# Norms and projections of x moved into the first half of a graph kernel's look

## The chip, the cores and the metric

The kernel runs on one core of one Trainium2 chip. The metric is the device time of one execution in microseconds, lower is better.

## The reference

Four graph layers on x (4096 x 256, float32) and a sparse adjacency matrix adj (4096 x 4096, int32, symmetric, with the diagonal; about 9 ones in a row). Each layer adds to x an attention over the neighbours of a normed x:

```
h = maximum(layernorm(x), 0)
x = x + GNN_l(h, adj)
GNN_0: Wh = (h @ W) in 4 heads; e = leaky_relu(s_i + s_j, 0.2) where adj, else -inf; elu(softmax(e) @ Wh)
GNN_1: one head, slope 0.01; h @ W + softmax(e) @ h
GNN_2: 4 heads with biases; softmax(e) @ x'
GNN_3: scaled dot product attention with q, k, v, masked by adj
```

## The kernel before

The kernel first looks at the whole adjacency matrix and makes from it, for each node, a list of at most 24 neighbours. Then each layer gathers the table rows of the neighbours by indirect DMA (GpSimd) and works on 32 tiles of 128 nodes, sorted by degree. Only the first phase, the look, is touched by the change. Every later step waits for it: the nodes' ranks (`vec_rank`, lines 1088 to 1108) release GpSimd's sends of x, projected rows and lists to their ranked places (`gp_send`), and the layers begin behind these.

The look goes over 32 pieces, q = 0 to 31, four to a strip s = q // 4. A piece is 1024 rows by 512 columns of adj, on the chip 128 partitions x 8 x 512 int32, 2.1 MB. Five engines work on it, each through its own program in order, held together by semaphores:

- SP (`sp_look`) requests the pieces. There are four buffers, so piece q is requested when conversion q-4 has ended (line 607). It also requests the x tiles, four at a time: group 0 at the start, group g = q // 4 + 1 ahead of piece q at q = 2, 6, ..., 26 (lines 603 to 605).
- ScalarE (`act_look`) converts a piece to fp8 (line 785) into one of two buffers. Between conversions it copies the strip's counts and words out of PSUM (`act_keys`), takes the square root for the norm, and does its part of the first layer's rows: `act_hidden2` (norm and relu of two tiles), `act_turned2` (copy of their transposes from bank 6 to hT) and `act_rows2` (copy of two projected rows from bank 7 and the DMA of both to the table of layer 0). One pair of tiles takes two pieces: at odd q come the rows of pair m-1 and the hidden of pair m = q // 2, at even q the hT copy.
- TensorE (`pe_look`) multiplies the piece by powers of two (32 small matmuls, line 1428; "pile" below), and at odd q transposes the pair (`pe_hidden2`, line 1460), at even q projects the pair before (`pe_project2`, line 1470). At the first piece of a strip four matmuls (line 1424) start the sums anew; they wait for the keys of the strip before.
- VectorE (`vec_look`) does, for each strip, the statistics and the scale of four tiles (`vec_norm4`), and then for the strip before: words (line 1067, 1069), decode and pick (lines 1078 to 1165). After strip 4's pick comes `vec_bound` (lines 1172 to 1182). Behind the last strip's counts come the degrees, `hot` (line 1096), four matmuls of TensorE (lines 1446, 1448) and the scan (line 1098) that begins the ranks.

Both tiles of a pair share the one projection bank, so the second projection waits until the first row is copied (`e.wait_ge(self.tabbed, t)`). After q = 19 ScalarE and TensorE also work out a bound from the weights of layer 3 (lines 799 to 804, 1435 to 1440). Behind the last piece the last pair is still to be turned, projected and copied (lines 806, 807 and 1441).

Of the kernel before, what the change touches and what calls it, by code (L numbers as in the profile page):

```python
# [13 lines left out]
P = 128  # L14
N = 4096
D = 256
T = N // P
SLOTS = 24
# [431 lines left out]
class Sparse:  # L450
# [6 lines left out]
    def __init__(self, nc, ctx, io, ps):  # L457
# [42 lines left out]
        with ExitStack() as own:  # L500
            s2 = lambda n, s, d=F32: sb(n, s, d, own)
            self.pay = s2("pay_t", [P, T, PAY])
            self.adj = s2("adj", [P, 4, 8, 512], I32)
            self.a8 = s2("a8", [P, 2, 8, 512], FP8)
            self.bits_f, self.bits_i = s2("bits_f", [P, 8]), s2("bits_i", [P, 8], I32)
            self.bits = s2("bits", [P, 9], BF16)
            self.wrow_f, self.wrow = s2("wrow_f", [1, T, 9]), s2("wrow", [1, 9 * T], BF16)
            self.keys, self.piles = s2("keys", [P, 2, 4, 256]), s2("piles", [P, 2, 4, T])
            self.w24, self.lst = s2("w24", [P, 4, SLOTS]), s2("lst", [P, 4, SLOTS])
            self.wi, self.wf, self.base = s2("wi", [P, 96], I32), s2("wf", [P, 96]), s2("base", [P, 96])  # L510
            self.rest, self.flat = s2("rest", [P, 96]), s2("flat", [P, 4, SLOTS])
            self.top, self.exp = s2("top", [P, 4, DEEP, SLOTS]), s2("exp", [P, 4, DEEP, SLOTS], I32)
            self.cand, self.st4 = s2("cand", [P, 4, DEEP * SLOTS]), s2("st4", [P, 48])
            self.deg, self.most, self.fits = s2("deg", [P, T]), s2("most", [P, SLOTS - 1]), s2("fits", [P, SLOTS - 1])
            self.ramp, self.hot = s2("ramp", [P, SLOTS, T]), s2("hot", [P, SLOTS, T], BF16)
            self.below, self.incl = s2("below", [P, P], BF16), s2("incl", [P, SLOTS, T])
            self.rank_f, self.rank_i = s2("rank_f", [P, T]), s2("rank_i", [P, T], I32)
# [79 lines left out]
    def sp_look(self, e):  # L597
        io = self.io
        x = io["x"].rearrange("(t p) d -> p t d", p=P)
        self.sp_dma(e, self.pay[:, 0:4, 0:D], x[:, 0:4, :], self.x_in[0])  # L600
        self.sp_weights(e, LAYERS[0])
        for q in range(32):
            if q % 4 == 2 and q < 30:
                g = q // 4 + 1
                self.sp_dma(e, self.pay[:, 4 * g:4 * g + 4, 0:D], x[:, 4 * g:4 * g + 4, :], self.x_in[g])
            if q >= 4:
                e.wait_ge(self.conv, q - 3)
            s, r = q // 4, q % 4
            self.sp_dma(e, self.adj[:, r], io["adj"].rearrange("(b p) n -> p b n", p=P)[
                :, 8 * r:8 * r + 8, 512 * s:512 * s + 512], self.adj_in[r])  # L610
            if q == 4:
                for j, n in enumerate("qk"):
                    a = GW + D * j
                    self.sp_dma(e, self.wx[0][:, :, a:a + D], io["W" + n].rearrange("(k p) n -> p k n", p=P), self.gw_in)
                    self.sp_dma(e, self.bx[0][0:1, a:a + D], io["b" + n].unsqueeze(0), self.gw_in)
                e.wait_ge(self.w_ok, 1)
                self.sp_weights(e, LAYERS[1])
                e.wait_ge(self.made, 14)
                for L in LAYERS:
                    self.sp_dma(e, self.tab_d[L.n][N:N + 1, :], self.past[0:1, 0:L.row], self.past_out)  # L620
        e.wait_ge(self.ranked, 2)
        self.sp_dma(e, self.tab_d[0][0:N, D + 4:D + 5].rearrange("(t p) o -> p (t o)", p=P), self.rank_f[:], self.rank_out)
        e.wait_ge(self.flagged, 1)
        self.sp_dma(e, self.flag_d, self.flag_i(), self.flag)
# [145 lines left out]
    def act_look(self, e):  # L770
        e.wait_ge(self.made, 3)
        e.activation(self.onesb[:], self.ones[:], ACT.Copy).then_inc(self.copied)
        e.wait_ge(self.shifted_w, 1)
        e.activation(self.bits[:, 0:8], self.bits_i[:].bitcast(F32), ACT.Copy).then_inc(self.copied)
        e.activation(self.bits[:, 8:9], self.ones[:, 0:1], ACT.Copy).then_inc(self.copied)
        e.wait_ge(self.made, 8)
        e.activation(self.wrow[:], self.wrow_f[:].rearrange("p r w -> p (r w)"), ACT.Copy).then_inc(self.copied)
        e.wait_ge(self.made, 10)
        e.activation(self.below[:], self.incl[:].rearrange("p d t -> p (d t)")[:, P:2 * P], ACT.Copy).then_inc(self.copied)
        for q in range(32):  # L780
            s, r, m = q // 4, q % 4, q // 2
            e.wait_ge(self.adj_in[r], 16 * (s + 1))
            if q >= 2:
                e.wait_ge(self.piled, q - 1)
            e.activation(self.a8[:, q % 2], self.adj[:, r], ACT.Copy, saturate=False).then_inc(self.conv)  # L785
            if r == 0:
                if s:
                    self.act_keys(e, s - 1)
                e.wait_ge(self.var_ok, s + 1)
                e.activation(self.st4[:, 36:40], self.st4[:, 32:36], ACT.Sqrt).then_inc(self.rooted)  # L790
                if m:
                    self.act_turned2(e, m - 1)
            elif r == 2:
                self.act_turned2(e, m - 1)
            else:
                if m:
                    self.act_rows2(e, m - 1)
                self.act_hidden2(e, m)
            if q == 19:
                w = self.wx[0][:, :, GW:GW + 2 * D]  # L800
                e.wait_ge(self.gw_in, 64)
                e.activation(w, w, ACT.Square).then_inc(self.squared)
                e.wait_ge(self.normsq, 1)
                e.activation(w[0:1, 0, :], self.bank(5)[0:1, :], ACT.Sqrt, scale=256.0).then_inc(self.rooted_w)
        self.act_keys(e, 7)
        self.act_turned2(e, 15)
        self.act_rows2(e, 15)

    def act_keys(self, e, s):

# [7 lines left out]

    def act_hidden2(self, e, m):

        st = self.st4
        e.wait_ge(self.normed, m // 2 + 1)
        e.wait_ge(self.turned, m)
        for j in range(2):
            t = 2 * m + j
            e.activation(self.hb[:, j, :], self.pay[:, t, 0:D], ACT.Relu, bias=st[:, 44 + t % 4:45 + t % 4],
                         scale=st[:, 40 + t % 4:41 + t % 4]).then_inc(self.hidden)
# [7 lines left out]
    def act_rows2(self, e, m):  # L835

        for t in (2 * m, 2 * m + 1):
            e.wait_ge(self.projected, t + 1)
            e.activation(self.pay[:, t, D:2 * D + 8], self.bank(7, 0, D + 8), ACT.Copy).then_inc(self.tabbed)  # L839
        e.wait_ge(self.tabbed, 2 * m + 2)  # L840
        e.dma_start(self.tab_d[0][0:N, :].rearrange("(t p) d -> p t d", p=P)[:, 2 * m:2 * m + 2, 0:D + 4],
                    self.pay[:, 2 * m:2 * m + 2, D:2 * D + 4], allow_slow_non_contiguous=True).then_inc(self.tab0_out, 16)
# [175 lines left out]
    def vec_look(self, e):  # L1018
# [3 lines left out]
        e.tensor_scalar(self.bits_i[:], self.bits_i[:], 23, None, ALU.logical_shift_left).then_inc(self.shifted_w)  # L1022
        self.vec_weights(e, LAYERS[0])
        for s in range(9):
            if s < 8:
                self.vec_norm4(e, s)
            if s == 8:
                self.vec_degrees(e, 7)
                self.vec_rank(e)
            if s:  # L1030
                self.vec_words(e, s - 1)
                self.vec_decode(e, s - 1)
                self.vec_pick(e, s - 1)
            if s == 5:
                self.vec_bound(e)
        self.vec_decide(e)

    def vec_norm4(self, e, s):

        st, vs = self.st4, self.vs  # L1040
        mv = st[:, 24:32].rearrange("p (j s) -> p j s", j=4)
        e.wait_ge(self.x_in[s], 16)
        e.wait_ge(self.hidden, 4 * s)
        for j in range(4):
            e.bn_stats(st[:, 6 * j:6 * j + 6], self.pay[:, 4 * s + j, 0:D]).then_inc(self.v)
            vs.up()
# [3 lines left out]
            vs.up()  # L1050
        e.wait_ge(self.v, vs.n)
        e.tensor_scalar(st[:, 32:36], mv[:, :, 1], EPS, None, ALU.add).then_inc(self.var_ok)
        e.wait_ge(self.rooted, s + 1)
        e.reciprocal(st[:, 40:44], st[:, 36:40]).then_inc(self.v)
        e.wait_ge(self.v, vs.up())
# [360 lines left out]
    def pe_look(self, e):  # L1416
        e.wait_ge(self.copied, 5)
        for q in range(32):
            s, r, m = q // 4, q % 4, q // 2
            e.wait_ge(self.conv, q + 1)  # L1420
            if r == 0:
                e.wait_ge(self.keyed, 2 * s)
# [5 lines left out]
                    x = e.matmul(self.bank(j, a, 9), self.a8[:, q % 2, b, P * j:P * j + P], self.bits[:], start=False,  # L1428
                                 stop=(8 * r + b == T - 1))
            x.then_inc(self.piled)  # L1430
            if r % 2:
                self.pe_hidden2(e, m)
            elif m:
                self.pe_project2(e, m - 1)
            if q == 19:
                w = self.wx[0][:, :, GW:GW + 2 * D]
                e.wait_ge(self.squared, 1)
                for c in range(2):
                    x = e.matmul(self.bank(5)[0:1, :], self.ones[:, 0:1], w[:, c, :], start=(c == 0), stop=(c == 1))
                x.then_inc(self.normsq)  # L1440
        self.pe_project2(e, 15)
        hot = self.hot[:].rearrange("p d t -> p (d t)")
        e.wait_ge(self.keyed, 16)
        e.wait_ge(self.hot_ok, 1)
# [18 lines left out]
    def pe_project2(self, e, m):  # L1463
# [1 line left out]
        e.wait_ge(self.hT_ok, m + 1)  # L1465
        e.wait_ge(self.w_ok, 1)
        for t in (2 * m, 2 * m + 1):
            e.wait_ge(self.tabbed, t)
            for k in range(2):
                x = e.matmul(self.bank(7, 0, cols), self.hT[:, t % 2, k, :], self.wx[0][:, k, 0:cols], start=(k == 0),  # L1470
                             stop=(k == 1))
            x.then_inc(self.projected)

# [176 lines left out]
```

## Time and profile before

| | us |
|---|---|
| median of 3 runs (2140.11 to 2146.01) | 2145.96 |
| the profiled execution | 2140.11 |
| its span | 2138.4 |
| VectorE busy in the span | 1493.9 (70%) |
| GpSimd busy | 1119.9 (52%) |
| ScalarE busy | 646.0 (30%) |
| TensorE busy | 528.7 (25%) |

The profile is of one execution. The busy shares are means over the look and the four layers. Times of rows are in microseconds from the start of the span; engines are PE (TensorE matmul), PEld (its weight loads), DVE (VectorE), ACT (ScalarE), POOL (GpSimd) and SP. "L785" is line 785. PEclk is the granted clock of TensorE, where 1.00 is 2.4 GHz and 0.50 is 1.2 GHz. An fp32 matmul stands in the trace as two records. The look reaches from 0 to 238 us.

### The profile page before, as it was taken

To read this page: it belongs to the slowest core of one execution; us is meant where nothing else is said; L and a number is where in the kernel's file an instruction comes from. 1 tells how busy PE (TensorE), PEld (TensorE's weight loads), DVE (VectorE), ACT (ScalarE), POOL (GpSimd) and SP (SyncE) were. 2 spreads that over 40 slices of the span, in tenths; PEclk is the share of its full clock that TensorE was granted. 3 is DMA by queue.
4 is the path that set the end of the run, shared out by engine and by line. 5 is a ranking of instruction groups with operands and counts; after the bars stand their busy time and mean duration, and the time that the engine had idled before them with its cause. 6 is when DMAs were issued, how large, how long until landed. Compare 5 with 4: busy or idle time off the path is not lost.

```text
span 2138.4 us, 11407 instructions
## 1 busy us (share of the span) xinstructions
PE 528.7 (25%) x2092; PEld 267.7 (13%) x2092; DVE 1493.9 (70%) x2390; ACT 646.0 (30%) x2067; POOL 1119.9 (52%) x1201
## 2 busy tenths in 40 slices
PE   3565201111222222233224224255353000000000
PEld 2334100101111111111112011121121000000000
DVE  3778736758778647588678367696584596888777
ACT  5777212223233311121122113133133222333233
POOL 0000467556565177476670765666542575665762
PEclk9755555555555555555555556666566555555555
DMA  9998495334344254344441544454343675665761
GB/s 359 388 384 306 123 235 124 97 101 108 94 114 107 66 122 128 83 131 111 108 131 36 127 123 112 125 144 136 106 115 127 164 225 173 187 192 169 224 193 48
DMA packets 171383, 328.56 MB, mean 154 GB/s; under 512 B 40094, under 2 KB 83111, under 8 KB 171304
## 3 DMA queue, kind: packets, MB, share of 16 engines
q0 software_dynamic: 65920, 197.88, 34.6%
q1 hardware_dynamic: 82600, 104.48, 14.8%
q10 hardware_dynamic: 22784, 25.40, 3.4%
q14 instruction: 60, 0.49, 0.1%
q8 instruction: 19, 0.31, 0.1%
HBM read 288.94 MB, written 38.72 MB: 153 GB/s over the span
## 4 chain that ended last, share of the span: by engine, by line
DVE 44%; issue 27%; another core or an unknown queue 9%; ACT 8%; PE 5%; DMA 3%; POOL 3%; ACTq 1%; SPq 1%; DVEq 0%; POOLq 0%
DVE s_y L1329 15%; DVE s_sc L1247 4%; DVE s_ring L1245 4%; DVE s_ring L1313 3%; DVE s_y L1341 3%; POOL s_ring L739 2%; ACT s_a L785 2%; PE ps L1470 2%; DMA s_adj<-in_adj_dram 2%; DVE s_xs L1362 2%; DVE ps L1338 1%; DVE s_stat L1010 1%; DVE ps L1266 1%; ACT s_pr L910 1%
## 5 line engine op out<-in xcount | busy, mean ns | idle before, releaser
L739 POOL DMA_INDIRECT s_ring<-s_tab,s_idx x1104 | 1052.1, 953 | 735.3 <-issue 361.2
L1329 DVE TENSOR_REDUCE s_y<-s_ring 128x256 f32<-128x2304 f32 (+4 forms) x96 | 429.4, 4473 | 0.1
L1313 DVE TENSOR_TENSOR s_ring<-s_ring,ps 128x2304 f32<-128x2304 f32 (+4 forms) x96 | 260.9, 2717 | 16.2 <-DVE ps L1266 8.6
L910 ACT ACTIVATE s_pr<-s_sc,s_least 128x9 f32<-128x9 f32 (+12 forms) x416 | 124.0, 301 | 327.2 <-issue 181.9
L1509 PE MATMUL ps<-s_wx,s_hT 128*128 128x258 f32 (+1 forms) x256 | 134.8, 682 | 139.8 <-issue 79.0
L1258 DVE RECIPROCAL s_total<-s_total 128x4 f32<-128x4 f32 (+1 forms) x128 | 21.8, 170 | 209.2 <-remote 84.2
L1501 PE MATMUL ps<-s_wx,s_hT 128*128 128x512 f32 x128 | 109.9, 1009 | 196.3 <-issue 128.9
L728 POOL DMA_INDIRECT s_pay<-s_pay_t,s_rank_i x32 | 31.4, 981 | 241.9 <-DVE s_rank_i L1108 232.4
L930 ACT ACTIVATE s_ring<-s_ring,s_pr 128x64 f32<-128x64 f32 x384 | 98.9, 335 | 148.9 <-issue 95.4
L785 ACT ACTIVATE s_a<-s_adj 128x4096 fp8e4<-128x4096 int32 x32 | 115.4, 3607 | 16.2 <-DMA s_adj<-in_adj_dram 16.2
L848 ACT ACTIVATE s_stat<-s_stat 128x1 f32<-128x1 f32 x96 | 28.1, 293 | 302.0 <-issue 157.5
L1245 DVE TENSOR_TENSOR s_ring<-s_ring,ps 128x2304 f32<-128x2304 f32 (+12 forms) x32 | 86.8, 2713 | 38.6 <-DMA s_ring<-s_tab,s_idx 38.6
L1481 PE MATMUL ps<-s_ident,s_tb 128*128 128x128 f32 x64 | 22.0, 448 | 352.2 <-ACT s_tb L866 131.5
L1481 PE MATMUL ps<-s_ident,s_hb 128*128 128x128 f32 x128 | 38.7, 399 | 277.9 <-issue 190.7
L1509 PEld LDWEIGHTS ps<-s_wx,s_hT 128*128 128x128 f32 x256 | 75.1, 323 | 178.0 <-issue 91.8
L1247 DVE TENSOR_REDUCE s_sc<-s_ring 128x36 f32<-128x2304 f32 (+12 forms) x32 | 87.0, 2720 | 1.1
L1230 DVE SCALAR_TENSOR_TENSOR s_sc<-s_ring 128x36 f32<-128x36 f32 (+9 forms) x96 | 17.6, 183 | 97.9 <-DMA s_ring<-s_tab,s_idx 97.9
L910 ACT ACTIVATION_READ_ACCUMULATOR s_pr<-s_sc,s_least 128x1 f32 x416 | 78.4, 189 | 21.4 <-issue 21.4
L875 ACT ACTIVATE s_hT<-ps 128x256 f32<-128x256 f32 x96 | 36.9, 384 | 147.9 <-remote 58.4
L1470 PE MATMUL ps<-s_wx,s_hT 128*128 128x264 f32 x128 | 67.5, 683 | 19.8 <-ACT s_pay_t L839 19.1
L1341 DVE TENSOR_REDUCE s_y<-ps 128x256 f32<-128x2560 f32 (+8 forms) x32 | 65.0, 2033 | 1.1
L1501 PEld LDWEIGHTS ps<-s_wx,s_hT 128*128 128x128 f32 x128 | 34.5, 297 | 235.7 <-issue 164.1
(170 smaller groups left out, 1199.6 us busy)
## 6 DMA issues: line engine op xcount, KB each, us to landing
s_adj<-in_adj_dram SPq DMA_DIRECT2D x32, 2048.0 KB, 16.2
s_ring<-s_tab,s_idx POOLq DMA_INDIRECT x1104
s_tab<-s_tb ACTq DMA_DIRECT2D x32, 256.0 KB
s_ring<-s_tab SPq DMA_DIRECT2D x32, 256.0 KB
s_ring<-s_pay SPq DMA_DIRECT2D x32, 132.0 KB
s_tab<-s_tb ACTq DMA_DIRECT2D x32, 132.0 KB
s_ring<-s_tab SPq DMA_DIRECT2D x32, 132.0 KB
s_tab<-s_pay_t ACTq DMA_DIRECT2D x16, 260.0 KB, 7.0
```

Source lines behind the costliest of these rows:

```text
L739: e.indirect_dma_start(g[:, k, 0:L.row], None, self.tab_d[L.n], bass.IndirectOffsetOnAxis(ap=self.idx[:, t, k:k + 1], axis=0)).then_inc(se ...
L785: e.activation(self.a8[:, q % 2], self.adj[:, r], ACT.Copy, saturate=False).then_inc(self.conv)
L910: m = e.activation(p[:, :, h], s[:, :, h], ACT.Exp, bias=self.least[:, j, h:h + 1], scale=-1.0, accum_out=self.total[:, j, h:h + 1])
L930: m = e.activation(v, v, ACT.Copy, scale=p[:, k, h:h + 1])
L1245: e.tensor_tensor(keys, keys, wide(self.bank(self.told_bank(n), 0, D), 1, k + 1), ALU.mult).then_inc(self.v)
L1247: e.tensor_reduce(s, keys.rearrange("p k (h d) -> p k h d", h=4), AX, ALU.add).then_inc(self.v)
L1313: e.tensor_tensor(g, g, wide(p, 3, L.hd), ALU.mult).then_inc(self.weighed)
L1329: e.tensor_reduce(y, g[:, :, 0:D].rearrange("p k d -> p d k"), AX, ALU.add).then_inc(self.agg)
L1341: e.tensor_reduce(y, over(self.product(0, b - SPARED + 1)), AX, ALU.add).then_inc(self.agg if b == k else self.v)
L1470: x = e.matmul(self.bank(7, 0, cols), self.hT[:, t % 2, k, :], self.wx[0][:, k, 0:cols], start=(k == 0), stop=(k == 1))
L1501: e.matmul(o, self.hT[:, j, k, :], wx[:, k, D:3 * D], start=(k == 0), stop=False)
L1509: x = e.matmul(o[:, 0:cols], self.hT[:, j, k, :], wx[:, k, 0:cols], start=(k == 0), stop=(k == 1 and l == 1))
```

## The change

All work on x in the look is moved to the first 16 pieces, with two tiles to every piece instead of two tiles to every second piece; the second 16 pieces have only conversion, keys and piles. Statistics and scale become two functions, the statistics with two buffers; the projections of a pair have two banks (7 and 5), so that each waits for the row copy of the pair before and not for that of its neighbour.

```diff
@@ sp_look
         for q in range(32):
-            if q % 4 == 2 and q < 30:
-                g = q // 4 + 1
+            if q % 2 == 0 and q < 14:
+                g = q // 2 + 1
                 self.sp_dma(e, self.pay[:, 4 * g:4 * g + 4, 0:D], x[:, 4 * g:4 * g + 4, :], self.x_in[g])
@@ act_look
             e.activation(self.a8[:, q % 2], self.adj[:, r], ACT.Copy, saturate=False).then_inc(self.conv)
-            if r == 0:
-                if s:
-                    self.act_keys(e, s - 1)
-                e.wait_ge(self.var_ok, s + 1)
-                e.activation(self.st4[:, 36:40], self.st4[:, 32:36], ACT.Sqrt).then_inc(self.rooted)
-                if m:
-                    self.act_turned2(e, m - 1)
-            elif r == 2:
-                self.act_turned2(e, m - 1)
-            else:
-                if m:
-                    self.act_rows2(e, m - 1)
-                self.act_hidden2(e, m)
+            if r == 0 and s:
+                self.act_keys(e, s - 1)
+            if q % 2 == 0 and q < 16:
+                st = self.st4[:, q // 2 % 2]
+                e.wait_ge(self.var_ok, q // 2 + 1)
+                e.activation(st[:, 36:40], st[:, 32:36], ACT.Sqrt).then_inc(self.rooted)
+            if q < 16:
+                self.act_hidden2(e, q)
+            if 0 < q < 17:
+                self.act_rows2(e, q - 1)
+            if q < 16:
+                self.act_turned2(e, q)
...
         self.act_keys(e, 7)
-        self.act_turned2(e, 15)
-        self.act_rows2(e, 15)
@@ act_rows2
-            e.activation(self.pay[:, t, D:2 * D + 8], self.bank(7, 0, D + 8), ACT.Copy).then_inc(self.tabbed)
+            e.activation(self.pay[:, t, D:2 * D + 8], self.bank(7 - 2 * (t % 2), 0, D + 8), ACT.Copy).then_inc(self.tabbed)
@@ vec_look
         for s in range(9):
-            if s < 8:
-                self.vec_norm4(e, s)
+            if s < 4:
+                self.vec_stats4(e, 2 * s)
+                self.vec_stats4(e, 2 * s + 1)
+                self.vec_scale4(e, 2 * s)
+            if s == 0:
+                self.vec_scale4(e, 1)
             if s == 8:
                 self.vec_degrees(e, 7)
                 self.vec_rank(e)
             if s:
                 self.vec_words(e, s - 1)
                 self.vec_decode(e, s - 1)
+                if s < 4:
+                    self.vec_scale4(e, 2 * s + 1)
                 self.vec_pick(e, s - 1)
@@ vec_stats4
         e.wait_ge(self.x_in[s], 16)
-        e.wait_ge(self.hidden, 4 * s)
+        if s > 1:
+            e.wait_ge(self.hidden, 4 * s - 4)
@@ pe_look
-            if r % 2:
-                self.pe_hidden2(e, m)
-            elif m:
-                self.pe_project2(e, m - 1)
+            if q < 16:
+                self.pe_hidden2(e, q)
+            if 0 < q < 17:
+                self.pe_project2(e, q - 1)
...
-        self.pe_project2(e, 15)
@@ pe_project2
         for t in (2 * m, 2 * m + 1):
-            e.wait_ge(self.tabbed, t)
+            if t > 1:
+                e.wait_ge(self.tabbed, t - 1)
             for k in range(2):
-                x = e.matmul(self.bank(7, 0, cols), self.hT[:, t % 2, k, :], self.wx[0][:, k, 0:cols], start=(k == 0),
+                x = e.matmul(self.bank(7 - 2 * (t % 2), 0, cols), self.hT[:, t % 2, k, :], self.wx[0][:, k, 0:cols], start=(k == 0),
                              stop=(k == 1))
```

`vec_scale4` is the second half of `vec_norm4` (reciprocal and shift, lines 1053 to 1056), unchanged but for the buffer.

## Rows read from the trace of the kernel before

**Rows 1.** Busy time by stretch: from:to, length, busy (instructions) of each engine, clock, DMA.
```profile
core 0: us, PE busy (x) PEld busy (x) DVE busy (x) ACT busy (x) POOL busy (x), PEclk, DMA share, GB/s
100.00:120.00 20.00, 12.98 (x120) 8.89 (x120) 17.88 (x81) 14.45 (x13) 0.00 (x0) 0.50 1.05 386
200.00:210.00 10.00, 5.97 (x45) 3.77 (x45) 7.22 (x34) 8.08 (x7) 0.00 (x0) 0.50 0.47 175
```
**Rows 2.** ScalarE in order of time: start, length, engine, line, operation, output and input, count.
```profile
93.00 3.60 ACT L785 ACTIVATE s_a<-s_adj 128x4096 fp8e4<-128x4096 int32 x1
...
96.51 0.26 ACT L815 ACTIVATE s_piles<-ps 128x128 f32<-128x128 f32 x1
...
97.57 0.20 ACT L790 ACTIVATE s_st<-s_st 128x4 f32<-128x4 f32 x1
...
104.49 0.39 ACT L839 ACTIVATE s_pay_t<-ps 128x264 f32<-128x264 f32 x1 [2.21 <-PE ps L1470]
...
105.38 1.09 ACT L826 ACTIVATE s_hb<-s_pay_t,s_st 128x256 f32<-128x256 f32 x2 [0.50 <-ACT s_pay_t L839]
106.38 3.60 ACT L785 ACTIVATE s_a<-s_adj 128x4096 fp8e4<-128x4096 int32 x1
109.89 0.57 ACT L833 ACTIVATE s_hT<-ps 128x512 f32<-128x512 f32 x1
110.37 3.60 ACT L785 ACTIVATE s_a<-s_adj 128x4096 fp8e4<-128x4096 int32 x1
...
118.35 3.60 ACT L785 ACTIVATE s_a<-s_adj 128x4096 fp8e4<-128x4096 int32 x1
```
**Rows 3.** The chain that ended last, around the end of the look: start, length, what.
```profile
226.22 2.14 PE ps L1470 x4
...
232.27 1.77 DVE s_incl L1098
```
**Rows 4.** TensorE in order of time.
```profile
97.82 1.11 PE L1424 MATMUL ps<-s_wrow,s_onesb 1*128 1x288 bf16 x4 [3.55 <-ACT s_keys L816]
98.86 1.02 PE L1428 MATMUL ps<-s_bits,s_a 128*128 128x9 bf16 x32
99.74 2.11 PE L1470 MATMUL ps<-s_wx,s_hT 128*128 128x264 f32 x4
...
106.53 1.11 PE L1460 MATMUL ps<-s_ident,s_hb 128*128 128x128 f32 x4 [1.24 <-ACT s_hb L826]
...
110.91 2.11 PE L1470 MATMUL ps<-s_wx,s_hT 128*128 128x264 f32 x4
114.30 2.12 PE L1470 MATMUL ps<-s_wx,s_hT 128*128 128x264 f32 x4 [1.28 <-ACT s_pay_t L839]
116.22 1.04 PE L1428 MATMUL ps<-s_bits,s_a 128*128 128x9 bf16 x32
```
**Rows 5.** VectorE in order of time: a strip's first and last operation, a scale, the bound.
```profile
43.87 1.40 DVE L1067 MAX8 s_w<-s_keys 128x8 f32<-128x256 f32 x4
...
62.77 0.25 DVE L1165 TENSOR_TENSOR s_pay_t<-s_flat,s_lst 128x92 f32<-128x92 f32 x1
...
98.02 0.16 DVE L1056 SCALAR_TENSOR_TENSOR s_st<-s_st 128x4 f32<-128x4 f32 x1
...
172.58 0.67 DVE L1172 SCALAR_TENSOR_TENSOR s_bx<-s_bx 1x512 f32<-1x512 f32 x1
...
175.07 0.14 DVE L1182 TENSOR_SCALAR s_stat<-s_stat 1x1 f32<-1x1 f32 x1
```
**Rows 6.** ScalarE's first conversion.
```profile
12.89 3.62 ACT L785 ACTIVATE s_a<-s_adj 128x4096 fp8e4<-128x4096 int32 x1 [8.68 <-DMA s_adj<-in_adj_dram]
```
**Rows 7.** ScalarE from the square behind piece 19 to the next conversion.
```profile
143.69 1.04 ACT L802 ACTIVATE s_wx<-s_wx 128x1024 f32<-128x1024 f32 x1
...
148.42 3.60 ACT L785 ACTIVATE s_a<-s_adj 128x4096 fp8e4<-128x4096 int32 x1
```
**Rows 8.** TensorE in order of time, and two stretches around 187 us.
```profile
187.11 0.66 PE L1460 MATMUL ps<-s_ident,s_hb 128*128 128x128 f32 x4 [1.29 <-ACT s_hb L826]
...
1404.08 1.13 PE L1505 MATMUL ps<-s_wx,s_hT 128*128 128x256 f32 x4
...
185.00:187.50 2.50, 1.21 (x37) 1.12 (x33) 2.33 (x11) 1.93 (x4) 0.00 (x0) 1.00 0.99 361
188.00:189.00 1.00, 0.00 (x0) 0.00 (x0) 0.86 (x5) 1.00 (x1) 0.00 (x0) 0.58 1.03 371
```

More of the change, by code:

```diff
@@ L512, in __init__ @@
             self.top, self.exp = s2("top", [P, 4, DEEP, SLOTS]), s2("exp", [P, 4, DEEP, SLOTS], I32)
-            self.cand, self.st4 = s2("cand", [P, 4, DEEP * SLOTS]), s2("st4", [P, 48])
+            self.cand, self.st4 = s2("cand", [P, 4, DEEP * SLOTS]), s2("st4", [P, 2, 48])
             self.deg, self.most, self.fits = s2("deg", [P, T]), s2("most", [P, SLOTS - 1]), s2("fits", [P, SLOTS - 1])
@@ L780, in act_look @@
         for q in range(32):
-            s, r, m = q // 4, q % 4, q // 2
+            s, r = q // 4, q % 4
             e.wait_ge(self.adj_in[r], 16 * (s + 1))
@@ L819, in act_hidden2 @@
     def act_hidden2(self, e, m):
-        st = self.st4
+        st = self.st4[:, m // 2 % 2]
         e.wait_ge(self.normed, m // 2 + 1)
@@ L1036, in vec_look, with vec_stats4 @@
         self.vec_decide(e)
-    def vec_norm4(self, e, s):
-        st, vs = self.st4, self.vs
+    def vec_stats4(self, e, s):
+        st, vs = self.st4[:, s % 2], self.vs
         mv = st[:, 24:32].rearrange("p (j s) -> p j s", j=4)
         e.wait_ge(self.x_in[s], 16)
-        e.wait_ge(self.hidden, 4 * s)
+        if s > 1:
+            e.wait_ge(self.hidden, 4 * s - 4)
         for j in range(4):
@@ L1052, in vec_norm4, with vec_scale4 @@
         e.tensor_scalar(st[:, 32:36], mv[:, :, 1], EPS, None, ALU.add).then_inc(self.var_ok)
+    def vec_scale4(self, e, s):
+        st, vs = self.st4[:, s % 2], self.vs
+        mv = st[:, 24:32].rearrange("p (j s) -> p j s", j=4)
         e.wait_ge(self.rooted, s + 1)
@@ L1418, in pe_look @@
         for q in range(32):
-            s, r, m = q // 4, q % 4, q // 2
+            s, r = q // 4, q % 4
             e.wait_ge(self.conv, q + 1)
```

## The prediction

> **What bounds the kernel now.** I read the busy shares by stretch first, because the change touches only the look (the first 238 us). The reader is to see there that the DMA engines are full (share 1.05, 386 GB/s) in the middle of the look and run dry before it ends: 0.47 from 200 to 210 us [rows 1]. A piece of adjacency is 128x4096 int32, 2.10 MB, so it takes 5.4 us at that rate; with the x tiles and table rows that go beside it, 4 pieces take 24.4 us. Next I read ScalarE in order of time. Four pieces, from the conversion at 93.00 to that at 118.35, take 25.35 us [rows 2]: ScalarE and DMA are nearly balanced, and ScalarE falls behind by about 1 us in 4 pieces, which is why the stream runs dry first. In the chain of waits the look ends with TensorE's last two projections (226.22 and the one after it) and then the scan of the ranks at 232.27 [rows 3], which releases GpSimd's 32 sends. The rest of the kernel waits for that scan, so I measure the look by when the scan starts.
>
> **What the change does to one piece of the first half.** In each of q = 0 to 15 ScalarE now does, in program order: conversion q; (keys, square root); hidden q; both row copies and the table DMA of q-1; the copy to hT of q. TensorE does: pile q; transposes of q; both projections of q-1. TensorE starts the projections of q-1 only behind the transposes of q; those need ScalarE's hidden q, which stands behind conversion q. The row copies wait for the projections, and the next conversion waits behind them. So the chain is a closed ring in which no conversion lies beside a projection. Before, a conversion ran beside one projection of each pair: the conversion at 110.37 covers the projection 110.91 to 113.02.
>
> The ring for an odd q, from the start of one conversion to that of the next, each term start to start:
> - conversion 3.50 (106.38 to 109.89) [rows 2];
> - start of hidden to start of transposes 1.15 (105.38 to 106.53) [rows 2, 4];
> - transposes to projections: the trace never has one behind the other. Their group lasts 1.11 [rows 4]; groups that follow on overlap by 0.15 to 0.2 (a projection group of 2.12 at 114.30 is followed by a pile at 116.22 [rows 4]). Bounds 0.7 (start of the last transpose) and 1.2; I take 0.95;
> - two projections in two banks, so with no wait between: 1.92 (114.30 to 116.22) and 2.12, and 0.04 to the copy: 4.1. Bounds 4.0 and 4.3;
> - second row copy, then the DMA issue: 0.89 (104.49 to 105.38); hT copy 0.48 (109.89 to 110.37) [rows 2].
> Sum 11.07 us. With a square root (q = 2, 6, ...) the reply of VectorE comes between: 0.65 (97.57, to the end of the operation at 98.02) [rows 2, 5], 11.7. With keys (q = 4, 8, 12) TensorE's ring is the longer one: conversion 3.50, start of keys to the four row matmuls 1.31 (96.51 to 97.82), these 1.04 (97.82 to 98.86), pile to the next group 0.87, then 0.95, 4.1, 0.89, 0.48: 13.1 [rows 2, 4]. Four pieces: 11.07 + 11.07 + 11.7 + 13.1 = 47 us, against 25.35 now.
>
> **Start and first half.** The second x load (0.52 MB, 1.35 us at 386 GB/s) is now ahead of the first piece on SP's queue, so the first conversion moves from 12.89 [rows 6] to 14.2. With its table load, the root and hidden, piece 1 starts at about 22.5 (it has landed by then). Then q2 33.6, q3 45.3, q4 56.4, and three rounds of 47 bring q16 to 197.4. The other x loads, now at every second piece, and the 16 table DMAs lie in a stream that needs 6.8 us per piece (2.63 MB) where the ring gives 11.8: hidden. If the ring were under 6.8 us they would cost what they do now. VectorE's split norms are hidden too: words, decode and pick of a strip take 19.15 us (43.87 to 63.02) [rows 5] plus 4 us of two groups' statistics, against 47; the second scale of a strip stands behind words and decode, which are done some 10 us before the root of q = 4s+2.
>
> **Second half.** q16 still has rows and two projections of piece 15: 11.7, so q17 at 209.1, q18 212.6, q19 216.1; the square and its root behind q19 cost 4.7 (143.69 to 148.42) [rows 7]: q20 at 224.3. The four buffers hold only pieces 16 to 19 here: piece 20 was requested when conversion 16 ended, 21 when 17 ended (212.6), and DMA had stood idle for much of the first half. From then the stream is the pace: 21 lands near 220, 31 ten transfers later, 274; last conversion ends near 278. But VectorE is later. The words of strip 4 start with keys(4) at 229.0; then strips 4, 5 and 6 in a row, 3 x 19.15, and the bound at 2.6 (172.58 to 175.21) [rows 5]: free at 289.1. So degrees of strip 7 start there and no longer at keys(7). Degrees and hot 1.3, TensorE's four count matmuls, no projection ahead of them, 1.6: the scan at 292.0, later by 59.7 us than 232.27 [rows 3].
>
> What this gives back is in that sum: the tail no longer has rows, hidden and projections behind the last conversion (216.29 + 3.6 = 219.9 to 232.27 is 12.4 us now; 4 if only DMA bound it).
>
> **The clock.** At the level of 1.2 GHz the group of transposes takes 1.11 and a projection 2.12. At a granted clock of 1.00 (2.4 GHz) the transposes at 187.11 take 0.66, and four matmuls of 256 columns at 1404.08 take 1.13 [rows 8]. (The page's 1.00 for the first 75 us does not show in durations: the projections there take 2.1 too.) The clock rose behind the pair of projections just before 187 and had begun to fall at 188 to 189 (0.58) [rows 8]. Of the look's 16 groups of transposes two ran at 0.66. The new ring has one dense stretch of 5.0 us (0.95 + 4.1) for every pause of 6, where now 4.7 with a gap of 0.5 is the densest. I expect a rise late in about half of the stretches, worth some 0.4 us, and gone before the next: 3 us in the half. Against: 292.0 - 3 = 289, the scan 57 us later than before.
>
> The Trainium skill (TensorE: Matmul & The Clock Gate, "What's actually happening") says that activity releases the throttle and idleness restores it. By that rule the doubled work per piece could hold the engine at its fast level through the whole first half; the rows show it falling in pauses shorter than the new ones. What that would give is the third rival.
>
> **Sum.** The profiled execution took 2140.1 us (span 2138.4). Nothing behind the scan changes: 2140.1 + 57 = 2197. The median of the runs shown, 2146.0, is 5.9 above this execution, and would give 2203. I forecast 2200, between them; the rivals' times are set against it (so many us later, plus 2143).
>
> **Rivals.**
> 1. VectorE isn't last, because strip 4 starts earlier or strips take less beside an idle ScalarE: then the last piece by DMA sets the end, conversion 31 at 278, pile 1.0, keys 0.3, 2.9 to the scan: 282, less 3: +47, 2190. For: the two paths are only 10 us apart. Against: strips last the same 18.6 busy us wherever I look. 10%.
> 2. The ring is hidden (the other side): TensorE's replies come while ScalarE converts, and a piece costs only ScalarE's own operations (3.5 + 1.0 + 0.3 + 0.9 + 0.5, and 0.4 as the mean of root and keys: 6.6 us). Then DMA stays full until its last byte near 203, as now, ScalarE is free to follow it, and the scan comes 4 + 4.5 us after that, at 211 to 220: 12 to 20 us gained, 2127. It decides if a piece takes under 6.8 us. For: DMA at 1.05 now and its idle share at 200 to 210 [rows 1]. Against: program order on both engines. 4%.
> 3. TensorE stays at 2.4 GHz in the first half: a piece's transposes fall by 0.45 and two projections by 1.9 (2 x (2.12 - 1.17), where 1.17 is 1.13 x 264/256 [rows 8]), 2.35 x 16 = 38 us less than 292: +22, 2165. For: the stretch gets denser. Against: pauses of 6 us. 7%; a part of it (half of the pieces) would be +41, 2184, 7%.
> 4. The ring has waits that I don't see (bank or semaphore latencies, VectorE late for a root): each 0.5 us per piece is 8 us, to 2210 or above. 8%.
>
> **Chances.** The forecast with its own spread 64%: unknown terms of the ring, 0.7 to 1.2 and 4.0 to 4.3 us, are worth -5 to +7 over 16 pieces, the path 2190 to 2212. Reaching to rivals 1, 4 and the half of 3: range 2180 to 2216. A measurement of this kernel tells 0.3% (6.4 us) from no change. Slower 0.95, same 0.01, faster 0.04 (rival 2).
>
> **What would show it.** Conversions 11 to 13 us apart up to q = 16, two projections back to back behind each group of transposes, ScalarE waiting some 5 us per piece for the second projection, DMA share about 0.6 to 100 and 200 us, VectorE without a gap over strips 4 to 6, and the scan near 289. Wrong would be conversions under 8 us apart, or ScalarE's row copies finding their projections done.

## The result and the profile after

The changed kernel took 2201.13 us (median of 12 runs, 2195.90 to 2215.84), the kernel before 2147.92 us in the same series. The ratio is 1.0254, 95% interval 1.0226 to 1.0282: 49 to 61 us slower. The forecast was 2200, the range 2180 to 2216. The profiled execution took 2198.25 us, its span is 2196.4 us against 2138.4.

The chain of waits can be followed through the start of the look only. There it goes from the conversion to the pile, the transposes, the projections and, over the second row copy, to the next conversion (start, length, what):

```profile
49.62 1.02 PE ps L1437 x32
50.64 1.07 PE ps L1468 x4
51.71 3.53 PE ps L1479 x8
...
56.65 3.61 ACT s_a L785
...
89.36 199.40 issue
```

From 89.36 us on it is one piece of time that no row explains. So the rest is read from the engines in order of time. First the busy time by stretch (the columns of [rows 1]: PE, PEld, DVE, ACT, POOL, clock, DMA share, GB/s):

```profile
core 0: us, PE busy (x) PEld busy (x) DVE busy (x) ACT busy (x) POOL busy (x), PEclk, DMA share, GB/s
100.00:120.00 20.00, 10.69 (x90) 8.15 (x91) 12.43 (x48) 11.40 (x13) 0.00 (x0) 0.60 0.61 207
120.00:140.00 20.00, 9.16 (x87) 7.15 (x86) 9.95 (x56) 11.66 (x13) 0.00 (x0) 0.67 0.62 211
180.00:200.00 20.00, 10.86 (x88) 7.85 (x88) 7.24 (x29) 9.33 (x12) 0.00 (x0) 0.59 0.63 224
210.00:220.00 10.00, 4.52 (x36) 1.27 (x36) 1.68 (x8) 6.34 (x6) 0.00 (x0) 0.50 1.05 388
260.00:270.00 10.00, 1.85 (x63) 1.67 (x60) 9.65 (x41) 6.75 (x2) 0.00 (x0) 0.50 0.53 196
```

Where the DMA engines were full before [rows 1], they are now busy for 0.6 of the time from 100 to 200 us. From 20 to 200 us ScalarE waits 65.6 us for projections and never for a piece. No engine is busy for more than 62% of the stretches from 100 to 200 us: none of them is the bound, the order is. From 210 on the stream is full again and ends between 260 and 270 us, 60 us later than before. One piece of the first half, ScalarE (piece 3, odd; to be read against [rows 2]):

```profile
45.95 3.61 ACT L785 ACTIVATE s_a<-s_adj 128x4096 fp8e4<-128x4096 int32 x1
49.46 1.08 ACT L823 ACTIVATE s_hb<-s_pay_t,s_st 128x256 f32<-128x256 f32 x2
53.51 0.39 ACT L836 ACTIVATE s_pay_t<-ps 128x264 f32<-128x264 f32 x1 [2.97 <-PE ps L1479]
55.27 0.39 ACT L836 ACTIVATE s_pay_t<-ps 128x264 f32<-128x264 f32 x1 [1.37 <-PE ps L1479]
56.16 0.60 ACT L830 ACTIVATE s_hT<-ps 128x512 f32<-128x512 f32 x1 [0.50 <-ACT s_pay_t L836]
56.65 3.61 ACT L785 ACTIVATE s_a<-s_adj 128x4096 fp8e4<-128x4096 int32 x1
```

and TensorE in the same piece and in a later one (against [rows 4]; L1437 is the pile, L1468 the transposes, L1479 both projections):

```profile
49.62 1.02 PE L1437 MATMUL ps<-s_bits,s_a 128*128 128x9 bf16 x32 [5.09 <-ACT s_a L785]
50.59 1.12 PE L1468 MATMUL ps<-s_ident,s_hb 128*128 128x128 f32 x4
51.50 3.73 PE L1479 MATMUL ps<-s_wx,s_hT 128*128 128x264 f32 x8
...
84.19 1.12 PE L1468 MATMUL ps<-s_ident,s_hb 128*128 128x128 f32 x4 [0.68 <-ACT s_hb L823]
85.09 2.85 PE L1479 MATMUL ps<-s_wx,s_hT 128*128 128x264 f32 x8
```

The two engines work in turn. TensorE waits 5.09 us for the conversion, then ScalarE waits 2.97 + 1.37 us for the projections, and the next conversion starts 10.70 us after this one. There were 15 such rings from piece 1 (24.55) to piece 16 (188.01): 10.90 us in the mean, where the kernel before took 6.3 (25.35 for four [rows 2]).

At the end of the look VectorE is last, not the last piece. Its rows (against [rows 3, 5]), with ScalarE's copy of the last counts between them:

```profile
220.27 1.41 DVE L1076 MAX8 s_w<-s_keys 128x8 f32<-128x256 f32 x4 [8.38 <-ACT s_keys L813]
...
271.59 0.28 ACT L812 ACTIVATE s_piles<-ps 128x128 f32<-128x128 f32 x1 [1.11 <-PE ps L1437]
...
280.17 0.28 DVE L1084 TENSOR_REDUCE s_deg<-s_piles 128x4 f32<-128x128 f32 x1
280.48 0.96 DVE L1105 TENSOR_TENSOR s_hot<-s_ramp,s_deg 128x768 bf16<-128x768 f32 x1
283.07 1.76 DVE L1107 TENSOR_TENSOR_SCAN s_incl<-ps,s_hot 128x768 f32<-128x768 f32 x1 [1.62 <-PE ps L1456]
```

From 220.27, the words of strip 4, no row of VectorE has a wait before it until the degrees at 280.17, though the last counts were copied out at 271.59. The scan starts at 283.1, 50.8 us later than at 232.27 [rows 3].

### The profile page after: what moved, and what is told of

Same layout as the page of the kernel before. It is cut to its first block, busy times and chain, and to the rows that moved or that the text cites. A ratio compares the mean times of both kernels' runs of the same rounds, so it can differ in the third digit from the quotient of the medians.

```text
span 2196.4 us, 11408 instructions
## 1 busy us (share of the span) xinstructions
PE 514.4 (23%) x2092; PEld 266.8 (12%) x2092; DVE 1492.9 (68%) x2390; ACT 648.9 (30%) x2067; POOL 1119.6 (51%) x1201
## 4 chain that ended last, share of the span: by engine, by line
DVE 40%; issue 32%; another core or an unknown queue 12%; ACT 6%; POOL 4%; PE 2%; DMA 2%; ACTq 1%; SPq 0%; DVEq 0%; POOLq 0%
DVE s_y L1338 14%; DVE s_sc L1256 4%; DVE s_ring L1254 4%; DVE s_ring L1322 3%; DVE s_y L1350 3%; POOL s_ring L739 2%; DVE ps L1347 1%; DVE s_xs L1371 1%; POOL s_pay L728 1%; ACT s_pr L907 1%; ACT s_a L785 1%; DVE s_stat L1007 1%; DMA s_ring<-s_tab,s_idx 1%; DVE ps L1275 1%
## 5 line engine op out<-in xcount | busy, mean ns | idle before, releaser
L1329 DVE TENSOR_TENSOR ps<-s_ring,ps 128x2304 f32<-128x2304 f32 (+9 forms) x38 | 62.7, 1650 | 1.3
```

The lines of the kernel that those rows point to most:

```text
L1329: return e.tensor_tensor(split(self.product(at, b - a)), split(g), wide(p, 3, L.hd), ALU.mult)
```

## The experiments

All scans are read from the profile of each kernel; ratios are to the kernel before on the same chip, with 95% intervals. The layers behind the scan differ by up to 31 us from profile to profile (below), so a total shows a difference in the scan only roughly, and the scan is the measure.

| kernel | scan starts | against before | total, median us | ratio |
|---|---|---|---|---|
| before | 232.3 | | 2147.9 | 1 |
| changed | 283.1 | +50.8 | 2201.1 | 1.0254 (1.0226 to 1.0282) |
| e1_order | 219.1 | -13.2 | 2142.5 | 0.9940 (0.9908 to 0.9973) |
| e2_pipe | 218.0 | -14.3 | 2139.8 | 0.9930 (0.9898 to 0.9962) |
| e3_onebank | 295.6 | +63.3 | 2223.8 | 1.0272 (1.0188 to 1.0356) |
| e4_xearly | 236.6 | +4.3 | 2154.8 | 1.0012 (0.9980 to 1.0044) |
| e5_late | 279.7 | +47.4 | 2192.9 | 1.0175 (1.0099 to 1.0252) |
| e6_twobanks | 217.5 | -14.8 | 2141.5 | 0.9953 (0.9924 to 0.9982) |
| e7_pipe_rank | 215.1 | -17.2 | 2144.2 | 0.9948 (0.9921 to 0.9975) |
| e8_warm | 276.5 | +44.2 | 2206.5 | 1.0228 (1.0171 to 1.0284) |

The kernels before of these runs had medians of 2152.3 (e1 to e4) and 2156.3 (e5 to e8).

**e1_order: is it the ring?** From the changed kernel:

```diff
@@ pe_look
         for q in range(32):
             s, r = q // 4, q % 4
+            if 0 < q < 17:
+                self.pe_project2(e, q - 1)
             e.wait_ge(self.conv, q + 1)
...
             if q < 16:
                 self.pe_hidden2(e, q)
-            if 0 < q < 17:
-                self.pe_project2(e, q - 1)
```

> The changed kernel with one difference: TensorE projects pair q-1 ahead of the pile of piece q and no longer behind the transposes of q, so that the projections lie beside conversion q. Theory (a ring in which no conversion lies beside a projection costs the time): the distance of two conversions in the first half falls from about 10.9 to about 7.3 us (6.85 for odd q, 7.2 with a root, 8.3 with keys), piece 16 starts near 134 instead of 188 us, VectorE's strips 4 to 6 then follow from 161, and the scan starts near 225 instead of 283, so 2140 to 2150 in all. Rival (VectorE's split norms or the early x loads hold the first half): the distance stays above 10 us and the scan above 270.

Measured: 6.83 us per piece in the first half (24.66 to 127.09 for 15), scan 219.1. Not one instruction was added or taken away; the same two projections now lie beside the conversion. ScalarE of this kernel:

```profile
93.36 3.61 ACT L785 ACTIVATE s_a<-s_adj 128x4096 fp8e4<-128x4096 int32 x1
96.87 1.08 ACT L823 ACTIVATE s_hb<-s_pay_t,s_st 128x256 f32<-128x256 f32 x2
97.86 0.65 ACT L836 ACTIVATE s_pay_t<-ps 128x264 f32<-128x264 f32 x2
...
99.73 3.61 ACT L785 ACTIVATE s_a<-s_adj 128x4096 fp8e4<-128x4096 int32 x1
```

The row copies wait for nothing and the next conversion comes after 6.37 us. Both figures are lower than expected (7.3 and 225); the odd pieces took some 6.4 us instead of 6.85. The scan starts 63.9 us earlier than in the changed kernel, more than the whole delay of 50.8, by the place of one call. VectorE's split norms and the x loads are unchanged in this kernel, so they are not what held the first half.

**e2_pipe: everything one piece behind.** From the changed kernel:

```diff
@@ act_look
-            if q < 16:
-                self.act_hidden2(e, q)
-            if 0 < q < 17:
-                self.act_rows2(e, q - 1)
-            if q < 16:
-                self.act_turned2(e, q)
+            if 0 < q < 17:
+                self.act_turned2(e, q - 1)
+            if 1 < q < 18:
+                self.act_rows2(e, q - 2)
+            if q < 16:
+                self.act_hidden2(e, q)
@@ pe_look
-            if q < 16:
-                self.pe_hidden2(e, q)
             if 0 < q < 17:
                 self.pe_project2(e, q - 1)
+            if q < 16:
+                self.pe_hidden2(e, q)
```

> The changed kernel with ScalarE's order at piece q: conversion q, keys, root, hT copy of q-1, rows of q-2, hidden q; and TensorE's: pile q, projections of q-1, transposes of q. Every step then waits for work of the piece before. Theory of the ring: 6.9 to 7.0 us from conversion to conversion, near the 6.8 that the stream needs; piece 16 near 128, keys of strip 4 near 156, scan near 220, that is 12 us earlier than in the kernel before, 2134. Rival (x work in the first half cannot be hidden there at all, because VectorE or DMA is in the way): scan not before 232.

Measured: 6.85 us per piece, piece 16 at 125.4, scan 218.0, 0.993 of the kernel before. In both kernels the DMA share is 1.05 from 20 to 200 us. Of the 15 conversions behind piece 1, six wait for their piece in e2 (6.5 us in all) and two in e1 (0.8 us). So near 6.8 us per piece e2 is held by the stream, as the bound in the second rival said, and in e1 the stream and ScalarE's own order are about level. Hiding the x work in the first half is possible; the order chosen in the change prevented it.

**e3_onebank: what the second bank is worth inside the ring.** The changed kernel with one bank again, in `act_rows2` and `pe_project2`:

```diff
-            ... self.bank(7 - 2 * (t % 2), 0, ...)
+            ... self.bank(7, 0, ...)
-            if t > 1:
-                e.wait_ge(self.tabbed, t - 1)
+            e.wait_ge(self.tabbed, t)
```

> The changed kernel with both tiles of a pair in the one projection bank 7 again, so that the second projection waits for the copy of the first row. If the second projection is on the ring: 0.4 to 0.6 us more per piece (copy 0.39 and two handovers), 6 to 10 us later scan (289 to 293), total 8 us more than the changed kernel. If it is beside other work: no difference.

Measured: 11.70 us per piece (24.26 to 199.70 for 15), 0.80 more than with two banks, scan 12.5 us later. A little above what was expected (0.4 to 0.6, and 6 to 10), since at 1.2 GHz two projections with a gap between them take 4.58 us from the first start to the last end, against 3.73 back to back. One of its four runs took 2195.3 us, the others 2223 to 2225, so the total does not tell it from the changed kernel; the scan does. TensorE of this kernel, a ring with both projections at 1.2 GHz:

```profile
133.84 1.12 PE L1468 MATMUL ps<-s_ident,s_hb 128*128 128x128 f32 x4 [0.68 <-ACT s_hb L823]
134.74 1.97 PE L1478 MATMUL ps<-s_wx,s_hT 128*128 128x264 f32 x4
137.19 2.13 PE L1478 MATMUL ps<-s_wx,s_hT 128*128 128x264 f32 x4 [0.48 <-ACT s_pay_t L836]
```

The first projection, right behind the transposes, takes 1.97, the one after a gap 2.13; right behind a pile one took 2.11 [rows 4].

**e4_xearly: only the x loads of the change, in the kernel before.**

```diff
@@ sp_look (of the kernel before)
-            if q % 4 == 2 and q < 30:
-                g = q // 4 + 1
+            if q % 2 == 0 and q < 14:
+                g = q // 2 + 1
```

> The kernel before with only the x loads of the change (groups 1 to 7 ahead of pieces 0, 2, ..., 12). Theory (the loads are hidden but for the first): first conversion at about 16 instead of 12.9, scan 0 to 3 us later than 232. Rival (the crowded early stream is what costs): scan 20 us or more later, total above 2165.

Measured: scan 236.6, 4.3 us later and so a little above the 0 to 3 expected; total 1.0012 of before, no difference that can be told. ScalarE's first conversion:

```profile
16.21 3.62 ACT L785 ACTIVATE s_a<-s_adj 128x4096 fp8e4<-128x4096 int32 x1 [12.00 <-DMA s_adj<-in_adj_dram]
```

It starts at 16.21 instead of 12.89 [rows 6], so one x load ahead of the first piece costs 3.3 us here and not the 1.35 that its bytes would take. The eight kernels with this load start their first conversion at 15.1 to 16.3, the two without it at 12.9 and 13.0: 2.0 to 3.4 us.

**e5_late: is VectorE last?** `vec_bound` moved behind the last strip's pick, in the changed kernel:

```diff
             if s:
...
-            if s == 5:
-                self.vec_bound(e)
+        self.vec_bound(e)
         self.vec_decide(e)
```

> The changed kernel with vec_bound (2.6 us of VectorE) moved from behind strip 4's pick to behind the last pick. Theory (VectorE's three strips in a row from 220.3 set the end of the look, not the stream, whose last conversion ends at 270.5): the scan starts 2.6 us earlier, 280.5 instead of 283.1. Rival (the last piece sets it): scan unchanged. Too small for the total; the scan is the measure.

VectorE of this kernel:

```profile
276.83 0.28 DVE L1083 TENSOR_REDUCE s_deg<-s_piles 128x4 f32<-128x128 f32 x1
...
279.73 1.76 DVE L1106 TENSOR_TENSOR_SCAN s_incl<-ps,s_hot 128x768 f32<-128x768 f32 x1 [1.62 <-PE ps L1455]
```

Measured: scan 279.7, 3.3 us earlier. 0.8 of it was there by piece 16 (187.20 instead of 188.01), so the move gave 2.5, as long as the moved code. The last conversion (266.35) and its counts did not set the end; VectorE did.

**e6_twobanks: the other part of the change alone.** The kernel before with projections alternating between banks 7 and 5, and the wait for the pair before; nothing moved.

```diff
@@ act_rows2, pe_project2 (of the kernel before)
-            ... self.bank(7, 0, ...)
+            ... self.bank(7 - 2 * (t % 2), 0, ...)
-            e.wait_ge(self.tabbed, t)
+            if t > 1:
+                e.wait_ge(self.tabbed, t - 1)
```

> The kernel before with the two projection banks alone; nothing is moved. ScalarE waited 2.22 us for the second projection at each of 16 pairs. Theory: that wait goes, a pair of pieces takes some 10.5 us of ScalarE instead of 12.65, so the stream (6.8 us per piece) sets the pace; conversion 31 near 208 to 212 instead of 216, then hidden, transposes and projections of the last pair as before: scan near 222 to 226, total 6 to 10 us less than before. Rival (the second bank does nothing because DMA is full anyway): scan at 232.

Measured: scan 217.5, 5 to 9 us before the 222 to 226 expected, total 0.9953. The last conversion starts 10.6 us earlier than before (205.67), below the 208 expected; another 4.2 us come behind it, where the expectation had the last pair as before (1.1 up to the degrees, and 3.1 less wait of the scan for TensorE). ScalarE of this kernel:

```profile
101.45 3.62 ACT L785 ACTIVATE s_a<-s_adj 128x4096 fp8e4<-128x4096 int32 x1 [0.20 <-DMA s_adj<-in_adj_dram]
104.97 0.58 ACT L833 ACTIVATE s_hT<-ps 128x512 f32<-128x512 f32 x1
107.44 3.62 ACT L785 ACTIVATE s_a<-s_adj 128x4096 fp8e4<-128x4096 int32 x1 [1.88 <-DMA s_adj<-in_adj_dram]
110.96 0.65 ACT L839 ACTIVATE s_pay_t<-ps 128x264 f32<-128x264 f32 x2
```

The waits for projections [rows 2] are nearly gone (4.3 us from 20 to 200 us, where it was 28.6), and ScalarE now waits for the stream instead (20.9, where it was 7.5). So the second bank alone brings 14.8 us. The rest of the change costs 65.6 us on top (217.5 to 283.1) in its own order, and next to nothing in the order of e1 or e2 (219.1, 218.0): in neither order did moving the x work bring a gain beside the bank's. The next version is 2.4 us better than this one, but its two further moves in VectorE were not tried here.

**e7_pipe_rank: a version aimed at both ends.** e2_pipe with `vec_bound` late and, in VectorE's loop,

```diff
-            if s == 8:
-                self.vec_degrees(e, 7)
-                self.vec_rank(e)
...
                     self.vec_scale4(e, 2 * s + 1)
+                if s == 7:
+                    self.vec_degrees(e, 7)
+                    self.vec_rank(e)
                 self.vec_pick(e, s - 1)
```

> The pipelined order (e2_pipe), with vec_bound behind the last pick and the degrees and ranks of VectorE ahead of strip 6's pick. In e2_pipe VectorE had words, decode and pick of strip 6 (19.2 us from the keys at 196) still to do when the last counts came at 212. Theory: the scan then starts 2.9 us behind the last counts, near 215 instead of 218.0, 17 us before the kernel before; total 0.992 of it or a little less. Rival (the last piece is not so early): scan at 218 or later.

VectorE of this kernel:

```profile
212.16 0.29 DVE L1083 TENSOR_REDUCE s_deg<-s_piles 128x4 f32<-128x128 f32 x1 [3.50 <-ACT s_piles L812]
...
215.07 1.76 DVE L1106 TENSOR_TENSOR_SCAN s_incl<-ps,s_hot 128x768 f32<-128x768 f32 x1 [1.62 <-PE ps L1455]
```

Measured: scan 215.1, as expected. Now the degrees wait 3.50 us for the last counts, so the stream ends the look. The total, 0.9948 (0.9921 to 0.9975), is below both kernels, by half a per cent against the one before, but cannot be told from e2_pipe's 0.9930: the 2.9 us are inside the spread.

**e8_warm: what the clock is worth.** The changed kernel with extra work in TensorE's pause (the results go to an unused bank):

```diff
             if 0 < q < 17:
                 self.pe_project2(e, q - 1)
+            if 0 < q < 16:
+                for _ in range(8):
+                    e.matmul(self.bank(4, 0, D), self.ident[:], self.wx[0][:, 0, 0:D], start=True, stop=True)
```

> The changed kernel with eight extra fp32 matmuls (128x256, into bank 4, unused result) behind the projections of each piece 1 to 15, in the pause of 5.1 us in which TensorE waits for the next conversion. Measures what the clock is worth in the ring. If TensorE stays at 2.4 GHz: transposes 0.66 instead of 1.12 and two projections 2.2 instead of 3.4 on average, 1.6 us less per piece, piece 16 some 25 us earlier (163 instead of 188) and the scan near 258. If the clock still falls between stretches: extra matmuls fit the pause (4 us of 5.1) and nothing moves, scan 283; if they overrun it, later.

TensorE of this kernel in two neighbouring rings (L1471 transposes, L1482 projections, L1446 the extra ones, L1433 the row matmuls of a strip's first piece):

```profile
49.77 0.66 PE L1471 MATMUL ps<-s_ident,s_hb 128*128 128x128 f32 x4
50.27 1.95 PE L1482 MATMUL ps<-s_wx,s_hT 128*128 128x264 f32 x8
52.05 3.62 PE L1446 MATMUL ps<-s_wx,s_ident 128*128 128x256 f32 x16
58.47 1.11 PE L1433 MATMUL ps<-s_wrow,s_onesb 1*128 1x288 bf16 x4 [2.80 <-ACT s_keys L813]
...
60.38 1.09 PE L1471 MATMUL ps<-s_ident,s_hb 128*128 128x128 f32 x4
61.27 3.73 PE L1482 MATMUL ps<-s_wx,s_hT 128*128 128x264 f32 x8
```

Neither expectation held. At 2.4 GHz the transposes take 0.66 and two projections 1.95, against 1.12 and 3.73: 2.24 us less in a ring, near the 2.35 of the third rival. But the engine had both in two rings only. The clock was 0.81 in the mean from 30 to 200 us although TensorE was busy 133.6 of these 170 us. Piece 16 started 5.6 us earlier, the scan 6.6, and the total, 1.0228, is not told apart from the changed kernel's.

In three of the four rings that begin with keys TensorE had paused for 2.80 us, and the transposes behind ran at 1.09; the first of these pauses stands between the two rings shown, and the granted clock was 1.00 up to 58 us and 0.50 from 59 to 65. In other rings the clock fell in the midst of work: from 72.5 to 75.5 us it was 0.50 with TensorE busy throughout, and the last pause, 1.40 us, had ended at 70.08. Why it fell there is open.

**The layers' own spread.** Behind the scan all ten kernels run the same code, but for the 2.5 us of `vec_bound` that e5 and e7 move there and a strip's pick in e7. From the scan to the end of the span their profiles show 1906.1 (before), 1913.3 (changed), and for e1 to e8 1922.1, 1920.2, 1927.9, 1919.8, 1902.3, 1920.3, 1924.3 and 1933.4. That is 31 us between the ends, without order by the scan; the kernel before was profiled in a short one. In which step of the gathers this arises was not studied.

## Why the prediction was right, and where a term was off

| step, us | predicted | measured |
|---|---|---|
| first conversion | 14.2 | 16.2 |
| start of piece 1 | 22.5 | 24.55 |
| 15 rings, piece 1 to 16 | 171.9 (174.9 less 3 for the clock) | 163.5 |
| piece 16 to piece 20 | 26.9 | 27.6 |
| piece 20 to strip 4's words | 4.7 | 4.7 |
| three strips and the bound | 60.1 | 59.9 |
| degrees to scan | 2.9 | 2.9 |
| scan | 289 | 283.1 |
| scan to the end against before | 0 | +7.2 |

1. The mechanism held, and the misses are in the sizes (2 to 4): one closed ring per piece, DMA idle beside it, the loads and statistics hidden (but for the first load), the buffers holding only pieces 16 to 19 at the turn, VectorE's strips as the last path. e1 shows the ring as the cause, e5 VectorE as the end of the look.
2. The start was 2.0 us too early. The term was the x load ahead of the first piece, sized by its bytes (1.35); e4 shows it at 3.3 without any other part of the change, and all eight profiles with it at 2.0 to 3.4.
3. The ring was 8.4 us too long over 15 pieces, for two reasons. Two projections back to back take 3.73 us at 1.2 GHz, while I had put together 1.92 and 2.12 from groups that stood apart; even my lower bound, 4.0 with the handover of 0.04, lay above the 3.77 measured. With the transposes-to-projections term at 0.91 (0.95 was taken), the rings at that clock come to 10.70 (odd), 11.35 (root) and 12.78 (keys), 169.3 in all. The clock made it 163.5, so it gave 5.9 and not 3.
4. Of the clock the direction was right: every group of transposes in the changed kernel runs at 1.1 us, so the fast level was gone before each new ring, and it rose late in many stretches of projections. A stretch in which it did and one in which it didn't:

```profile
53.50:55.30 1.80, 1.73 (x4) 0.50 1.05 390
66.00:67.40 1.40, 1.30 (x5) 0.84 1.03 392
```

(These are stretches of TensorE alone: length, busy, clock, DMA share, GB/s.) In the first the second projection runs at 0.50, and the pair took 3.73; in the second the clock had risen, and the pair that ends there took 3.02. It did so in more than half of the rings: the 16 groups took 2.85 to 3.87, 3.36 in the mean. The third rival's mechanism, the fast level kept, did not occur, and e8 shows that more work in the pause does not bring it safely. The Trainium skill (TensorE: Matmul & The Clock Gate, "HAM oscillation — how this bites in real kernels") describes a loop whose pause puts the clock back in every iteration; the transposes at 1.1 us in each ring agree with it. In e8 the clock fell behind pauses of 2.80 us too, but also from 72.5 to 75.5 us in unbroken work, and there the measurement decides: a pause alone does not explain it.
5. "Nothing behind the scan changes" was right of the code, but the two profiled executions differ by 7.2 us there. The look came out 5.9 us shorter than forecast (50.8 against 56.7), and this +7.2 cancels it in the span, 58.0 against 57 forecast. That the total fell 1.1 us from the 2200 is luck in the same way: the forecast added 57 to 2143, the medians are 2147.9 and 53.2. By the medians the change cost 53.2 us (interval 49 to 61), which agrees with the scan's 50.8.

The first rival was near: the last counts were out 8.6 us before VectorE reached the degrees, and in e7 the stream is the bound again. The second fell for this order of calls but is what e1 and e2 do, and the fourth fell too: the rings had no waits that the profile of before didn't hold.

## What to carry to other kernels

Before moving work between engines, write down each engine's program order for one round and follow the waits until they return to the start: what lies on that ring adds up, however idle the engines are, and moving one call by one place (e1) was worth 64 us here. Price a second buffer apart from the move that it comes with: it gave 15 us alone, and the move gave none in the orders tried. And when two groups will run back to back for the first time, don't build their price from groups that stood apart.

## What the runs showed of the hardware

- One 0.52 MB load ahead of the first piece delayed it by 2.0 to 3.4 us (3.3 in e4), where its bytes are 1.35 us of the stream at 386 GB/s.
- Two projections of two 128x264 fp32 matmuls each take 3.73 us back to back behind the transposes at 1.2 GHz, 1.95 at 2.4 GHz, and 1.97 + 0.48 + 2.13 with a gap between them at 1.2 GHz.
- TensorE busy for 79% of 170 us was granted 0.81 of its clock in the mean and fell back to 1.2 GHz behind pauses of 2.80 us and also within unbroken work (e8).
- The same layers' code took 1902 to 1933 us in ten profiles, so changes of a few microseconds in the look are seen in the trace alone.
